# Preparing the edges between the projection tiles of a graph attention layer, softmax shifts beside the first gathers, means on ScalarE

## The diff under test

- `constants`, `edge_phase` and `node_phase` become one block. The weights are loaded and folded first; the rest of the edge work runs behind chosen node tiles, for which the first five passes of four tiles are written out. The counting matmuls read bf16 in place of f32.
- The turning of the edge rows moves from `shift_phase` to tiles 13 to 19.
- The rest of `shift_phase` moves into `message_phase`. The indices are copied first, so that GpSimd can issue the first two groups, and then wait for the flag that says whether the span is small. The largest logits come from a TensorE transpose, a VectorE reduction and a matmul in place of the GpSimd instruction.
- In `node_update_phase` GpSimd does nothing; ScalarE scales the sums in eight pieces of 64 columns, VectorE adds them to x, the rings of inputs are eight deep and inputs are loaded five tiles ahead.

The diff below is cut; the helpers whose bodies are left out hold the operations of `edge_phase` and `shift_phase` as they were.

```diff
--- before.py
+++ after.py
+def prepare_phase(nc, c, w, x, table, src, dst, W_src, b_src, W_dst, b_dst, W_val, b_val, attn_l, attn_r, src_pad, dst_pad,
+                  dst_rows):
...
+        starts = sb("starts", [ET // FC, FC, NT], BF16)
...
+        passed = sb("passed", [NT, STEPS + 1], BF16)
...
+            sp.dma_start(src_pad[0:E].rearrange("(a b) -> a b", b=800), src.rearrange("(a b) -> a b", b=800)).then_inc(padded, 16)
+            sp.dma_start(dst_pad[0:E].rearrange("(a b) -> a b", b=800), dst.rearrange("(a b) -> a b", b=800)).then_inc(padded, 16)
+            for i, a in enumerate((attn_l, attn_r)):
+                sp.dma_start(w.attn[:, i], a.rearrange("(o h) f -> o (h f)", o=1).broadcast_to([P, D])).then_inc(attn_in, 16)
+            for i, b in enumerate((b_src, b_dst)):
+                sp.dma_start(w.blog[:, i], b.rearrange("(o n) -> o n", o=1).broadcast_to([P, D])).then_inc(attn_in, 16)
+            sp.wait_ge(pads_ready, 2)
+            sp.dma_start(src_pad[E:EPAD].rearrange("(o n) -> o n", o=1), pad[:, 0]).then_inc(padded, 16)
+            sp.dma_start(dst_pad[E:EPAD].rearrange("(o n) -> o n", o=1), pad[:, 1]).then_inc(padded, 16)
+            sp.dma_start(w.wlog[:, 0], W_src.rearrange("(k p) n -> p k n", p=P)).then_inc(src_w_in, 16)
+            sp.dma_start(w.wlog[:, 1], W_dst.rearrange("(k p) n -> p k n", p=P)).then_inc(dst_w_in, 16)
+            load(0, 0)
+            load(1, 1)
+            sp.dma_start(w.bias[:, 0:D], b_val.rearrange("(o n) -> o n", o=1).broadcast_to([P, D])).then_inc(values_in, 16)
+            sp.dma_start(w.proj[:, :, 0:D], W_val.rearrange("(k p) n -> p k n", p=P)).then_inc(values_in, 16)
+            load(2, 2)
+            sp.wait_ge(padded, 64)
+            sp.dma_start(dst_i[:, :, :], dst_pad.rearrange("(p j e) -> p j e", j=FC, e=P)).then_inc(dst_in, 16)
...
+                if isinstance(i, int) and i == 17:
+                    sp.wait_ge(dst16_ready, 1)
+                    sp.dma_start(dst_rows.rearrange("(c p e) -> p c e", p=P, e=P), dst16[:, :, :]).then_inc(dst16_out, 16)
+            tiles(sp, None, NT, 4, step, PIECES)
+            sp.wait_ge(dst16_out, 16)
             sp.wait_ge(row_out[0], 16 * (NT // 2 + 1))
             sp.wait_ge(row_out[1], 16 * (NT // 2))
...
+            pool.memset(pad[:, 1], FAR).then_inc(pads_ready, 1)
+            pool.wait_ge(tiles_ready, 1)
+            for which, pad_rows in enumerate((src_pad, dst_pad)):
+                for ch in range(SCH):
+                    pool.indirect_dma_start(
+                        out=edge_rows[:, which, ch], out_offset=None, in_=pad_rows.rearrange("(t e) -> t e", e=P),
+                        in_offset=bass.IndirectOffsetOnAxis(ap=tile_i[:, ch:ch + 1], axis=0)).then_inc(rows_in, 16)
...
+            def attend(i):
+                for k in range(KC):
...
+            def fold(i):
...
+                for k in range(KC):
+                    dve.tensor_reduce(w.proj[:, k, D + i * H:D + (i + 1) * H], w.wlog[:, i, k].rearrange("p (h f) -> p h f", h=H), AX_X, ALU.add)
+                return dve.tensor_reduce(w.bias[:, D + i * H:D + (i + 1) * H], w.blog[:, i].rearrange("p (h f) -> p h f", h=H), AX_X, ALU.add)
...
+                dve.tensor_copy(c.control[:, 0:NWORD], word[:, :])
+            constants()
+            dve.wait_ge(attn_in, 64)
+            dve.wait_ge(src_w_in, 16)
+            attend(0)
+            dve.wait_ge(dst_w_in, 16)
+            attend(1)
             normalise(0, 0, 0)
+            fold(0)
+            fold(1).then_inc(proj_ready, 1)
             normalise(1, 1, 0)
+            dve.wait_ge(proj_ready, 1)
+            dve.wait_ge(values_in, 32)
...
                 evacuate(i, r % 2, 2 * k + r // 2)
-
-            tiles(dve, link, NT, 4, step)
+                if not isinstance(i, int):
+                    return
+                if i == 1:
+                    find_starts()
+                if i == 3:
+                    find_last_steps()
+                if i == 4:
+                    find_blocks(range(0, 4))
+                if i == 5:
+                    find_blocks(range(4, SCH))
+                if i == 6:
+                    find_tiles()
+                if i == 9:
+                    find_changes()
+                if i == 10:
+                    weigh_changes()
+                if i == 11:
+                    make_control()
+            tiles(dve, link, NT, 4, step, PIECES)
...
+            def copy_block_row():
+                act.wait_ge(brow_done, 1)
+                act.copy(brow[:, 0:512], ps_b[0])
+                act.copy(brow[:, 512:STEPS + 1], ps_b[1]).then_inc(brow_ready, 1)
+                act.wait_ge(brow_ready, 1)
+                act.copy(c.block_of_step[:, :], brow[:, 0:STEPS])
...
+            def keep_turned(n):
+                act.wait_ge(turned, n + 1)
+                out, ch = (c.step_src, c.step_dst)[n // SCH], n % SCH
+                act.copy(out[:, ch * P:(ch + 1) * P], ps_e[n % 2][:, 0:P]).then_inc(kept, 1)
...
+                    return
+                if i == 8:
+                    copy_block_row()
+                if i == 11:
+                    widen_sources()
+                if i == 12:
+                    offset_targets()
+                if i == 13:
+                    act.wait_ge(rows_ready, 2 * SCH)
+                    act.copy(dst16[:, :, :], step_rows[:, 1]).then_inc(dst16_ready, 1)
+                if 13 <= i < 13 + SCH:
+                    keep_turned(2 * (i - 13))
+                    keep_turned(2 * (i - 13) + 1)
...
+            def count_starts():
+                pe.wait_ge(counted, 1)
+                for j in range(FC):
+                    pe.matmul(ps_c, c.ones16[0:ET // FC, :], starts[:, j], start=j == 0, stop=j == FC - 1)
+                for j in range(FC):
+                    ins = pe.matmul(ps_l, starts[:, j], c.ones16[0:ET // FC, 0:1], start=j == 0, stop=j == FC - 1)
+                ins.then_inc(summed, 1)
+            def count_passed():
+                pe.wait_ge(passed_ready, 1)
+                pe.matmul(ps_b[0], c.ones16[0:NT, 0:1], passed[:, 0:512], start=True, stop=True)
+                pe.matmul(ps_b[1], c.ones16[0:NT, 0:1], passed[:, 512:STEPS + 1], start=True, stop=True).then_inc(brow_done, 1)
+            def turn_rows(n):
+                pe.wait_ge(rows_ready, n + 1)
+                wait(pe, kept, n - 1)
+                pe.transpose(ps_e[n % 2][:, 0:P], step_rows[:, n // SCH, n % SCH], c.ident[:, :]).then_inc(turned, 1)
...
+            pe.wait_ge(values_in, 32)
+            pe.wait_ge(proj_ready, 1)
             def step(i, r, k):
                 if exists(i + 1):
                     transpose(i + 1, (r + 1) % 2)
                 project(i, r % 2)
-
-            tiles(pe, None, NT, 4, step)
-
-
...
+            pool.wait_ge(flag_ready, 1)
+            with pool.If(is_wide(pool)):
+                gather_step(0)
+                with pool.Fori(1, STEPS) as s:
+                    gather_step(s)
+            with pool.Else():
+                pass
+            for q in range(2, U, 2):
+                gather_two(q, q % Q)
             looped(pool, None, 1, NPASS, one_pass)
             gather_two(NG, NG % Q)
...
+            el = c.logit[:, :].rearrange("p (t a h) -> p t a h", a=2, h=H)
+            link(dve.tensor_scalar(node_z[:, :, :], el[:, :, 0], -1.0, None, ALU.mult))
+            dve.tensor_reduce(top[:, 0], el[:, :, 0].rearrange("p t h -> p h t"), AX_X, ALU.max)
+            dve.tensor_reduce(top[:, 1], node_z[:, :, :].rearrange("p t h -> p h t"), AX_X, ALU.max).then_inc(top_ready, 1)
+            dve.wait_ge(top_turned, 1)
+            link(dve.tensor_reduce(most_of[:, :], ps_top, AX_X, ALU.max))
+            dve.tensor_scalar(on_diagonal[:, :], c.ident[0:2 * H, 0:2 * H], most_of[:, 0:1], None, ALU.mult).then_inc(most_ready, 1)
+            dve.wait_ge(top_spread, 1)
+            link(dve.tensor_copy(gtop[:, :, :].rearrange("p a h -> p (a h)"), ps_gtop))
+            dve.tensor_copy(bound[:, 0:NT * H].rearrange("p (t h) -> p t h", h=H), gtop[:, 0:1].broadcast_to([P, NT, H]))
+            link(dve.tensor_tensor(span[:, :], gtop[:, 0], gtop[:, 1], ALU.add))
+            link(dve.tensor_reduce(widest[:, :], span[:, :], AX_X, ALU.max))
+            link(dve.tensor_scalar(wide[:, :], widest[:, :], SPAN, None, ALU.is_gt))
+            dve.tensor_copy(wide_i[:, :], wide[:, :]).then_inc(flag_ready, 1)
...
+                pass
+            shift = el[:, :, 0]
+            link(dve.tensor_tensor(node_z[:, :, :], bound[:, 0:NT * H].rearrange("p (t h) -> p t h", h=H), el[:, :, 1], ALU.add))
+            link(dve.scalar_tensor_tensor(shift, node_z[:, :, :], NEG_SLOPE, node_z[:, :, :], ALU.mult, ALU.max))
...
+                if part < 2:
+                    link(dve.tensor_tensor(rests, rests, parts[:, :, part], ALU.subtract))
+            dve.engine_nop().then_inc(shifted, 1)
             for g in range(4):
                 turned_hots(g, g, 0)
...
```

(187 more changed lines are left out.)

379 lines of the change are left out of this document (89 added, 290 removed).

## What the kernel has to compute

```python
xn = layernorm(x)                                             # no scale or offset
v, el, er = xn @ W_val + b_val, heads(xn @ W_src + b_src, attn_l), heads(xn @ W_dst + b_dst, attn_r)
e = leaky_relu(el[src] + er[dst], 0.2)                        # one per edge and head
w = exp(e - segment_max(e, dst)[dst])
x = x + segment_sum(v[src] * w, dst) / max(segment_sum(w, dst), 1e-16)
g = softmax over experts of (layernorm(x) @ Wr + br), top 1
x = x + g * (relu(layernorm(x) @ W1[expert] + b1) @ W2[expert] + b2)
```

## Baseline

| stretch | what runs | PE | DVE | ACT | POOL | PE clock | DMA share |
|---|---|---|---|---|---|---|---|
| 0 to 45 | constants, edges, weights | 7.42 | 24.90 | 0.09 | 17.01 | 1.00 | 0.48 |
| 45 to 259 | node tiles | 201.43 | 120.14 | 39.05 | 0.00 | 0.99 | 0.38 |
| 259 to 284 | shifts, to the first gather | 7.12 | 14.18 | 13.14 | 0.95 | 0.51 | 0.19 |
| 284 to 1380 | messages | 901.67 | 857.27 | 295.37 | 821.70 | 0.94 | 0.83 |
| 1380 to 1538 | node update | 128.38 | 129.34 | 44.43 | 115.51 | 0.51 | 0.81 |
| 1538 to 1829 | routing, experts | 241.14 | 156.05 | 54.21 | 127.37 | 0.91 | 0.41 |

### One profiled run, no edit

One profiled execution on the slowest core, in us unless ns is written; L12 is line 12 of the kernel. 1 busy time (PEld: TensorE's weight loads), 2 busy tenths in 40 slices (PEclk: granted clock), 3 DMA queues, 4 the chain that ended last, 5 costly groups with the idle time before them and its releaser, 6 DMA issues. The chain is left out here.

```text
span 1829.7 us, 39132 instructions
## 1 busy us (share of the span) xinstructions
PE 1487.2 (81%) x8645; PEld 1210.6 (66%) x8646; DVE 1301.9 (71%) x3464; ACT 446.3 (24%) x1664; POOL 1082.5 (59%) x1196
## 2 busy tenths in 40 slices
PE   1899964888889798789889787888785995699996
PEld 1788843666667676667767666767665885466664
DVE  5566645878878787778878786878775997555553
ACT  0112122222222222223223232323232331122221
POOL 3000006777777777777777777777745884544442
PEclk9999986999999999989999898999996555799998
DMA  4344416888888888888888888888866996633331
GB/s 144 114 129 134 131 63 194 244 242 244 239 245 260 244 242 254 254 249 250 256 252 263 250 254 247 258 258 273 237 180 200 275 275 238 197 123 119 123 117 46
DMA packets 137808, 380.30 MB, mean 208 GB/s; under 512 B 23504, under 2 KB 27602, under 8 KB 137132
## 3 DMA queue, kind: packets, MB, share of 16 engines
q0 software_dynamic: 76608, 252.16, 47.4%
q1 hardware_dynamic: 53036, 95.10, 16.1%
q10 hardware_dynamic: 7776, 28.32, 4.4%
HBM read 323.47 MB, written 54.70 MB: 207 GB/s over the span
## 5 line engine op out<-in xcount | busy, mean ns | idle before, releaser
L811 PE MATMUL msg_ps_sum<-msg_message,msg_hot 128*128 128x260 f32 x3328 | 837.9, 406 | 143.2 <-DVE msg_message L676 61.2
L632 POOL DMA_INDIRECT msg_rows<-node_table,msg_index x840 | 801.7, 954 | 239.7 <-issue 226.1
L811 PEld LDWEIGHTS msg_ps_sum<-msg_message,msg_hot 128*128 128x128 f32 x3328 | 645.3, 200 | 255.8 <-issue 157.7
L676 DVE TENSOR_TENSOR msg_message<-msg_rows,msg_ps_chain 128x2048 f32<-128x2048 f32 x208 | 473.0, 2274 | 0.0
L725 ACT COPY msg_stage<-logit 128x48 bf16 x848 | 194.4, 231 | 133.7 <-issue 65.1
L658 DVE TENSOR_SCALAR msg_hot<-lane,step_dst 128x128 f32<-128x128 f32 x856 | 192.0, 296 | 0.0
L266 PE MATMUL nod_ps_v<-proj,nod_xT 128*128 128x264 f32 x784 | 185.9, 391 | 0.0
L731 ACT ACTIVATE msg_ps_chain<-msg_z 128x32 f32<-128x32 f32 x210 | 42.2, 201 | 504.5 <-DVE msg_z L670 458.3
L266 PEld LDWEIGHTS nod_ps_v<-proj,nod_xT 128*128 128x128 f32 x784 | 147.8, 194 | 23.5
L796 PEld LDWEIGHTS msg_ps_chain<-msg_stage,msg_hotT 128*128 128x128 bf16 x2544 | 91.0, 96 | 99.1 <-issue 65.6
L796 PE MATMUL msg_ps_chain<-msg_stage,msg_hotT 128*128 128x16 bf16 x2544 | 95.6, 170 | 56.4 <-ACT msg_stage L725 48.7
(11 more groups left out here) (182 smaller groups left out, 1376.4 us busy)
## 6 DMA issues: line engine op xcount, KB each, us to landing
msg_dst_wide<-dst_rows ACTq DMA_DIRECT2D x54, 512.0 KB, 5.9
msg_rows<-node_table,msg_index POOLq DMA_INDIRECT x840, 4.3
node_table<-nod_row SPq DMA_DIRECT2D x49, 260.0 KB, 2.1
sums<-msg_out SPq DMA_DIRECT2D x49, 260.0 KB, 4.1
upd_agg<-sums SPq DMA_DIRECT2D x49, 260.0 KB, 3.8
x_rows<-upd_row SPq DMA_DIRECT2D x49, 257.0 KB, 4.0
nod_xt<-in_x SPq DMA_DIRECT2D x48, 256.0 KB, 2.7
upd_xt<-in_x SPq DMA_DIRECT2D x48, 256.0 KB, 4.4
```

The lines of the kernel that those rows point to most:

```text
L632: pool.indirect_dma_start(out=rows[:, r, j], out_offset=None, in_=table, in_offset=bass.IndirectOffsetOnAxis(ap=index[:, r, j:j + 1], axis ...
L676: dve.tensor_tensor(message[:, b, :, 0:D].rearrange("p g (h f) -> p g h f", h=H), rows[:, q, :, 0:D].rearrange("p g (h f) -> p g h f", h=H ...
L811: ins = pe.matmul(ps_sum[:, half * BANK:][:, bass.ds(at, SUM // 2)], hot[:, q, j], message[:, q % 2, j, half * (SUM // 2):(half + 1) * (SU ...
```

## Measured

Run time went down by 1.6%.

The new kernel takes 1793.16 us (median of 4 executions, 1792.47 to 1793.79), the kernel before 1824.09 us beside it (1819.61 to 1831.38). The ratio is 0.9841, 95% interval 0.9811 to 0.9871: 31 us less, 24 to 34 us by the interval. In 29 more executions the kernel before took 1813.59 to 1832.83 us, median 1823.25. Its profiled execution (1831.48 us) was one of the longer ones, that of the new kernel (span 1790.90 us) an ordinary one. The surplus lies in the message stage: in two more traces with the message block of before, the update begins at 1371.4 and 1371.6 us, not at 1386.67.

The account below looks back on a forecast made before the run. The prediction took TensorE to bound the node stretch and the gathers to pace most of the message stage. Its terms, -19 + 9 - 19 + 12 = -17 us, gave 1806 us, range 1788 to 1828.

Parts of the forecast that it names:

- its four terms: Whole kernel: start -19, work between node tiles +9, message block -19, node update +12, together -17 us.
- The start: Before the first projection: weight loads issued earlier, first projection near 34 us instead of 53.4, removing 19 us.
- Work between the node tiles: Node stretch, bound by TensorE: turned rows, counts and a few stalls added there count in full, 9 us more.
- the feared stalls behind VectorE's pieces: Node stretch: TensorE stalling a few times behind VectorE's extra pieces, counted within the 9 us added.
- The message block: Block boundary and message stage: gathers set the pace and start earlier, stage moves forward 17 to 22 us, 19 taken.
- the lead of the gathers: Message loop, a follow-up's rival theory: standstills come from gathers running further ahead; no chance given.
- The update: Node update: ScalarE's 2.1 us of pieces plus 0.9 older work, tile about 3.05 us against 2.81, 12 us more.
- The strongest way to the other side: Node update: each 64-column piece costs 0.35 us, tile 3.9 us, 53 us more, kernel 1848 us; slower had chance 0.14.

## Afterwards

### Why the forecast held, though three of its four terms missed

The forecast was 1806 us, faster, with a range of 1788 to 1828; the kernel takes 1793.16 us, 31 us less than before in place of 17. Its sum was -19 (start) + 9 (work put between the node tiles) - 19 (message block) + 12 (update). Measured, the same four terms are about -19, +1, -5 and -8. The direction is the prediction's own merit; that the total lies inside the range is partly luck, since the message block gave 14 us less than forecast while the node tiles and the update together gave 28 more.

The main causes of the 31 us: the merged start gives 18 (19 at the first projection, less 1 between the tiles), the update 8, and the message block the remaining 5. The 5 are a gain of about 17 from the earlier first gather, of which about 12 are lost again to longer standstills of TensorE.

- **The start, right.** Loading and folding the weights first, in one block with the tiles, brings the first projection from 53.40 to 34.30 us: 19.1 us.
- **Work between the node tiles, wrong.** The prediction held that what TensorE gets there counts in full, 9 us. From the first projection to the last tile taken it is 202.3 us before and 203.4 after: 1.1 us. The step that failed is the size of this work. The added instructions take about 4 us on TensorE (14 turned rows 2.7 us, the counts 1.3), not 9, and part is won back: all projecting matmuls together took 183.6 us in place of 185.9, the first tile's 16 alone 4.94 in place of 6.17. TensorE waited for VectorE about 3 us in both traces, so the feared stalls behind VectorE's pieces didn't come.
- **The message block, right in what sets the pace, wrong in size.** The prediction took 17 to 22 us, because the gathers set the pace and their start moves by 22 us toward the end of the node tiles. It moved by 23.5. That an earlier start of the gathers moves the end holds: with the gathers put behind the shift chain (first gather 13.7 us later, first message 7) the kernel took 1809.04 us, 16 more. But the block gave 5 us by medians (13.0 between the two traces, of which 8 are the long execution of before). The step that failed is that the rest of the stage stays as it was. From 1000 us on TensorE's sums fall behind, and GpSimd waits for indices 17.6 us in the whole stage in place of 5.5. With half of the summing matmuls left out these waits were 0.5 us and the update began 27.5 us sooner, so TensorE held the stage.
- **What was not seen: the place of TensorE's loop.** At each jump back of the message loop TensorE stands, 3.4 to 5.8 us before (46.3 us in all) and 3.4 to 11.7 after (89.9 us). 65 small matmuls that are never executed, ahead of TensorE's loop, brought this to 52.1 us and the kernel to 1780.51 us. Never executed instructions ahead of the loops of TensorE, VectorE and ScalarE in the kernel before raised it to 85.5 us and that kernel from 1826.98 to 1839.84 us. So rewriting the phases ahead cost 12 to 15 us by where the loop came to stand (12 by the medians of the new kernel with and without the 65 matmuls, 15 against the kernel before timed beside each, 13 in the kernel before), and neither the lead of the gathers nor the new instructions themselves did. Moving VectorE's and ScalarE's loops of the new kernel as well gave nothing more (1781.01 us). The Trainium skill ("Runtime: NRT & Kernel Launch", section "Instruction fetch mechanics") states that the instruction memory of an engine is refilled in blocks of 256 instructions, that TensorE's holds 2048, and that a taken branch to a target outside the current window of two blocks waits until the target's block is fetched. By a count of the built program (four instructions for an f32 matmul, as the trace has two matmuls and two weight loads for each, two for a bf16 matmul or a transpose) TensorE's message loop has 3338 instructions, so each jump back leaves what is held; its head stood at 34 modulo 256 in the kernel before and in the new kernel with the 65 matmuls, and at 160 in the new kernel and in the kernel before with its loops moved. The runs agree that the place matters; no row shows the fetch itself, and other places were not tried, so what makes a place good or bad stays open.
- **The update, wrong in sign.** The prediction added ScalarE's durations to 3.0 us and set the tile at 3.05 us against 2.81 before, 12 us more in all; the update alone, put into the kernel before, took 8 us off (1814.84 against 1823.25 us). Two steps failed. The first was to add ScalarE's pieces and its older work (2.1 and 0.9 us expected; 2.02, 0.29 and 0.56 measured) as if each began after the one ahead had ended: ScalarE is busy 117.8 us for 44 tiles, 2.68 each, and a tile takes 2.75 us on average. The second was to compare with a steady 2.81 us: the tiles of the kernel before came every 2.92 us on average, as VectorE waited for inputs and at the jumps back of its loop. Of the 0.41 us by which the difference per tile was off, 0.30 are the first and 0.11 the second. The prices were near: eight pieces take 2.02 us (2.1 expected), VectorE's pass fell from 1298 to 546 ns, and the addition costs 686 ns. Rings of eight and loads five tiles ahead alone took 5.2 us off that stretch in the trace; in the kernel's whole time (ratio 0.9992, interval 0.9968 to 1.0017) they were too small to tell.

The sum as measured: -18 - 8 - 17 + 12 = -31 us. The -17 is what remains when the others are taken from the whole, and with 15 in place of 12 it would be -20; the run with late gathers supports it but doesn't measure all of it. The strongest way to the other side, pieces so slow that a tile takes 3.9 us, did not come; from the prediction's own 0.35 us for a piece and 0.9 us of older work the tile would be 3.7 us. The mean of one piece is 337 ns, near the 0.35 of that way, but eight of them overlap to 2.02 us. Reading the mean alone would have cost the sign here.

### What to carry to other kernels

Before moving work off a critical path into a stage with an engine that is nearly full, look at what a loop that follows does at its jumps back: a standstill without a releaser, once per pass, depends on where the loop stands, and kernels that differ only by instructions that are never executed ahead of it differed by 12 to 13 us of 1800 here. When such a rewrite gives less than its trace promises, compare those standstills first, and try a few never executed instructions ahead of the loop; which number helps has to be tried, as two places alone were measured here. When a stage with loops gets deeper rings, look whether its loop pass became longer too. For short instructions in a row on ScalarE, price the row from starts and ends, not as a sum of durations.

### What the runs showed of the hardware that was not expected

- TensorE's standstill at the jump back of one and the same loop was 3.5 to 5.7 us or 3.4 to 11.7 us (52.1 or 89.9 us in eleven jumps), by nothing but 65 matmuls ahead of the loop that are never executed.
- GpSimd's instruction across the partitions takes 0.39 us, but 5.8 us ahead of it and 8.2 us ahead of the small addition 18 us later GpSimd stands without a releaser. In the new kernel, without this instruction, GpSimd stands 0.5 us ahead of its first gather. No run took this part alone, so whether the instruction causes both waits isn't shown. GpSimd's timeline before, 258 to 285 us:

```profile
265.01 0.39 POOL L458 PARTITION_ALL_REDUCE shi_gtop<-shi_top  x1 [5.81 <-issue]
275.14 0.10 POOL L623 MEMSET msg_junk<- 1x9 f32 x1 [9.73 <-POOLq L414]
283.45 0.34 POOL L629 TENSOR_TENSOR msg_junk<-msg_junk 1x1 f32<-1x1 f32 x1 [8.21 <-issue]
```

- The same VectorE pass over 128x512 f32 takes 546 ns on average with GpSimd idle and 1298 to 1333 ns while GpSimd works on tiles of the same size.
